# Idle matmuls in TensorE's waits, from the first memset to the first exponential of an attention and expert kernel

## The chip, the cores and the metric

One core of one Trainium2 chip runs the whole program. The time is device time in microseconds (us) of one execution. TensorE (PE) does matrix products; VectorE (DVE), ScalarE (ACT) and GpSimd (POOL) do elementwise work, copies and reductions; SyncE (SP) issues DMA transfers. Each engine runs its own list of instructions in order and waits on semaphores.

## The reference

Four sequences of 512 tokens with 128 channels pass one transformer layer:

```python
x = x + attn(layernorm(x))        # 16 heads of 8 channels, q = xWq+bq, k = v = xWk+bk
x = x + moe(layernorm(x))         # 8 experts, the best 2 of each token, 128 -> 512 -> 128
```

Attention is softmax(q k^T / sqrt(128)) v per head over all 512 tokens.

## The kernel before, in words

The attention of a batch has two products with the same scores. One, in the layout token x key, only gives the row maxima: TensorE writes a 128x512 tile of scores to PSUM and VectorE reduces it (64 such tiles a batch: 16 heads by 4 token tiles; maximum m belongs to head m//4, token tile m%4). The maxima are written into the augmented queries (`q_aug`), which are turned again (the job "qr"), so that the second product, in the layout key x token, already holds score minus maximum. ScalarE takes its exponential (`weights`, L769), and TensorE multiplies it with the values (`values`, L1260). All queues are written out by hand: `slots(b)` runs over 16 slots a batch, each with four or five maxima (`score_max` L1211 on PE, `row_max` L860 on DVE), two pairs of score tiles (`score_pair`, L1246), one `values`, and side jobs through the PSUM tile MISC. The experts come after the fourth batch.

Ahead of the first slot stands a front that runs once. In the order of PE's list:

- WARM = 9 matmuls of `ident16` with the first, zeroed part of `q_aug` into the PSUM tile AV (L1379), whose results nobody reads; they wait for the three constants of GpSimd and for the first memset of VectorE (L1093).
- `turn_x` (L1172): four transposes of the normalised first batch `xn`, each waiting for its VectorE instruction (L827). VectorE copies the result to `xT` (L873).
- `project` four times (L1177, 128x256 fp32 each, two records each in the profile). It waits for `s_w` (the four transfers of L335 to L338) and for `xT`. After each pair VectorE adds the bias (`first_add_bias`, L833).
- ScalarE makes the fp16 high parts (`hi_part`, L632: two for k, two for q), VectorE the low parts (`first_lo_part`, L849: k, then q).
- `turn_k` (L1186) and `turn_q` (L1196): 16 transposes of 128x128 fp16 each. `turn_k` waits for ScalarE's second high part and VectorE's first low part, `turn_q` for the two of q. ScalarE copies kT (L637), VectorE qT (L855), each in two halves.
- One transpose of the small rows (L1391), waiting for their DMA.
- `first_score_max(m)` for m = 0, 2, ... 14 (LEAD = 16; L1226): a pair of 128x512 scores with 32 rows of weights, into one of two pairs of PSUM banks. From m = 4 on it waits until the maximum pair before the last is done. VectorE reduces each pair with one instruction (`first_row_max`, L867).
- `fill_misc(("qr", 0, 0))` (L1233), for which the 16 first maxima must be done; ScalarE copies it to `qT1` (L661); then the slots begin, first `score_max` 16, which waits for `km_in[0]`, the transfers of kT into `kTm` (L359), and `score_pair` 0.

On SP's list the transfers of the first batch, the weights wqk and bqk, W1, the small rows, x[1], x[2] and W2 come first, then the spread of kT into kTm (L359), which waits for GpSimd's memset of kTm (L472) and ScalarE's kT. VectorE's list begins with the memsets of `q_aug` (L1093) and `k_aug` (L1094), then the statistics of the first batch (L814), which wait for its transfer. In slot 0, after its five maxima, VectorE also takes the statistics of the second batch (L814 again, then L819 to L822), and goes on with `row_max` 21.

Of the kernel before, what the change touches and what calls it, by code (L numbers as in the profile page):

```python
# [11 lines left out]
F16 = mybir.dt.float16  # L12
# [3 lines left out]
P = 128  # L16
# [4 lines left out]
def preln_attention_moe(nc, x, wq, bq, wk, bk, w_gate, W1, b1, W2, b2, out):  # L21
# [3 lines left out]
    B, N, C = x.shape  # L25
    H, Dh = 16, C // 16
    E, _, F = W1.shape
    T = N // P
    G = H // 4
# [15 lines left out]
    with ExitStack() as ctx:  # L45
        def sb(name, shape, dt):
            return ctx.enter_context(nc.sbuf_tensor(name, shape, dt))

        def psum(name, shape, dt):
            return ctx.enter_context(nc.psum_tensor(name, shape, dt))  # L50

        def sem(name):
            return ctx.enter_context(nc.semaphore(name))
# [6 lines left out]
        ident16 = sb("ident16", [P, P], F16)  # L60
# [4 lines left out]
        two = sb("two", [P, P], F16)  # L65
        thr = sb("thr", [P, E, 4], F32)
        blk = sb("blk", [P, NB, E], F32)
        wqk = sb("wqk", [P, 2 * C], F32)
        bqk = sb("bqk", [P, 2 * C], F32)
        cols = sb("cols", [P, E], F32)  # L70
# [21 lines left out]
        q_aug = sb("q_aug", [P, 2, T, H, 32], F16)  # L92
# [67 lines left out]
        AV = psum("AV", [P, N], F32)  # L160
# [7 lines left out]


        s_const = sem("s_const")  # L170
        s_w = sem("s_w")
        s_rows = sem("s_rows")
        s_wf = [sem("s_w1"), sem("s_w2")]
# [23 lines left out]
        s_aug0 = sem("s_aug0")  # L197
# [42 lines left out]
        LAG = 2  # L240
        LEAD = 16
        QR = [-1, 3, 7, 11]
        WARM = 9
        W_SLOTS = (0, 1, 2, 7, 8, 9, 12, 13)

        def blocks_after(b):
# [557 lines left out]
        def _(dve):  # L804
            chain = [0]

            def link(ins):
                chain[0] += 1
                ins.then_inc(dve_chain, 1)
                dve.wait_ge(dve_chain, chain[0])  # L810
# [272 lines left out]
            def read_grid():  # L1083
# [6 lines left out]
                dve.tensor_copy(thr[:, :, :], thr_i[:, :, :])  # L1090
                link(dve.tensor_copy(blk[:, :, :], blk_i[:, :, :]))

            dve.memset(q_aug[:, 0, :, :, :].rearrange("p t h r -> p (t h r)").bitcast(U32), 0).then_inc(s_aug0, 1)  # L1093
            dve.memset(k_aug[:, :, :, :].rearrange("p t h r -> p (t h r)").bitcast(U32), 0).then_inc(s_aug0, 1)  # L1094
            first_stats(0)
# [71 lines left out]
        def _(pe):  # L1167
            def turn_x(b, dst):

                for t in range(T):  # L1170
                    pe.wait_ge(ln_done[0], T * b + t + 1)
                    last = pe.transpose(dst[:, P * t:P * t + P], xn[:, 0, t, :], ident[:, :])  # L1172
                return last

            def project(t, dst):

                return pe.matmul(dst[:, 256 * (t % 2):256 * (t % 2) + 256], xT[:, P * t:P * t + P], wqk[:, :],  # L1177
                                 start=True, stop=True)

            def turn_k(b, n, dst):  # L1180

                pe.wait_ge(aug_hi, 5 * b + 2)
                pe.wait_ge(aug_lo, 2 * b + 1)
                for g in (2 * n, 2 * n + 1):
                    for t in range(T):
                        last = pe.transpose(dst[:, N * (g % 2) + P * t:N * (g % 2) + P * t + P],  # L1186
                                            k_aug[:, t, 4 * g:4 * g + 4, :].rearrange("p h r -> p (h r)"), ident16[:, :])
                return last

            def turn_q(b, n, dst):  # L1190

                pe.wait_ge(aug_hi, 5 * b + 4)
                pe.wait_ge(aug_lo, 2 * b + 2)
                for g in (2 * n, 2 * n + 1):
                    for t in range(T):
                        last = pe.transpose(dst[:, N * (g % 2) + P * t:N * (g % 2) + P * t + P],  # L1196
                                            q_aug[:, b % 2, t, 4 * g:4 * g + 4, :].rearrange("p h r -> p (h r)"), ident16[:, :])
                return last
# [15 lines left out]
            def first_score_max(m):  # L1214


                if m == 0:
                    pe.wait_ge(kT_done, 1)
                    pe.wait_ge(qT_done, 1)
                if m == 2:  # L1220
                    pe.wait_ge(qT_done, 2)
                if m >= 4:
                    pe.wait_ge(sm_max, m - 2)
                rows_h = slice(32 * (m // 4), 32 * (m // 4) + 32)
                for t in (m % 4, m % 4 + 1):
                    pe.matmul(ST[:, m // 2 % 2, t % 2, :], qT0[rows_h, 0, 0, P * t:P * t + P], kT[rows_h, 0, :],  # L1226
                              start=True, stop=True).then_inc(sm_full, 1)

            def turn_qr(b, g):

                pe.wait_ge(sm_max, SM_N * b + 16 * (g + 1))
                for t in range(T):
                    last = pe.transpose(MISC16[:, P * t:P * t + P],  # L1233
                                        q_aug[:, b % 2, t, 4 * g:4 * g + 4, :].rearrange("p h r -> p (h r)"), ident16[:, :])
                return last
# [28 lines left out]
            def turn_out(b, g):  # L1264

                pe.wait_ge(av_done, G * b + g + 1)
                for t in range(T):
                    last = pe.transpose(MISC[:, P * t:P * t + P], avs[:, g % 2, P * t:P * t + P], ident[:, :])  # L1268
                return last

            def turn_xg(gq):

                pe.wait_ge(xg_in[gq % XR], 16 * (gq // XR + 1))
                for j in range(group_len(gq)):
                    for a in range(2):
                        last = pe.transpose(MISC16[:, P * (2 * j + a):P * (2 * j + a) + P],
                                            xg[:, 4 * (gq % XR) + j, P * a:P * a + P], ident16[:, :])
                return last

            def turn_x2(b):  # L1280

                for t in range(T):
                    pe.wait_ge(ln_done[1], T * b + t + 1)
                    last = pe.transpose(MISC[:, P * t:P * t + P], xn[:, 1, t, :], ident[:, :])
                return last

            def logits(b):

                pe.wait_ge(misc_free, misc_no["x2", b] + 1)
                for t in range(T):  # L1290
                    last = pe.matmul(MISC[:, E * t:E * t + E], x2f[:, P * t:P * t + P], cols[:, :], start=True, stop=True)
                return last
# [55 lines left out]
            def fill_misc(job):  # L1348

                pe.wait_ge(misc_free, misc_no[job])  # L1350
                if job[0] == "x":
                    last = turn_x(job[1], MISC)
                if job[0] == "pr":
                    pe.wait_ge(misc_free, misc_no["x", job[1]] + 1)
                    project(2 * job[2], MISC)
                    last = project(2 * job[2] + 1, MISC)
                if job[0] == "k":
                    last = turn_k(job[1], job[2], MISC16)
                if job[0] == "q":
                    last = turn_q(job[1], job[2], MISC16)  # L1360
                if job[0] == "qr":
                    last = turn_qr(job[1], job[2])
                if job[0] == "out":
                    last = turn_out(job[1], job[2])
                if job[0] == "xg":
                    last = turn_xg(job[1])
                if job[0] == "x2":
                    last = turn_x2(job[1])
                if job[0] == "lg":
                    last = logits(job[1])  # L1370
                if job[0] == "rk":
                    last = rank_tokens(job[1])
                last.then_inc(misc_full, 1)

            pe.wait_ge(s_const, 3)

            pe.wait_ge(s_aug0, 1)
            for _ in range(WARM):
                pe.matmul(AV[:, :], ident16[:, :], q_aug[:, 0, 0, :, :].rearrange("p h r -> p (h r)"), start=True, stop=True)  # L1379
            turn_x(0, SM[0]).then_inc(xT_full, 1)  # L1380
            pe.wait_ge(s_w, 64)
            pe.wait_ge(xT_done, 1)
            for n in range(2):
                project(2 * n, SM[n])
                project(2 * n + 1, SM[n]).then_inc(qk_full, 1)
            for n in range(2):
                turn_k(0, n, SM16[n]).then_inc(kT_full, 1)
            for n in range(2):
                turn_q(0, n, ST16[n]).then_inc(qT_full, 1)
            pe.wait_ge(s_rows, 32)  # L1390
            pe.transpose(MISC[:, 0:NROW], rows[:, :], ident[0:NROW, 0:NROW]).then_inc(misc_full, 1)  # L1391
            for m in range(0, LEAD, 2):
                first_score_max(m)
            fill_misc(("qr", 0, 0))
            for b in range(B):
                for s in slots(b):
# [53 lines left out]
```

## Time and profile before

| | us |
|---|---|
| median of 3 runs | 381.75 (381.08 to 383.67) |
| the profiled execution, its own time | 381.7 |
| its span, first to last instruction | 379.8 |
| outside the span | 1.9 |
| PE busy | 325.0 (86%) |
| DVE busy | 260.3 (69%) |
| ACT busy | 227.1 (60%) |
| POOL busy | 162.0 (43%) |

The profile has a page (busy shares, a view of 40 equal slices of 9.5 us, the costliest groups) and views of the trace: instructions in order of time, waits, the chain piece by piece, and busy time in chosen stretches. All begin at the start of the span. A record of a matmul holds the time until its result has drained, so that records of matmuls that follow each other overlap.

### The profile page before, as it was taken

The page shows a single profiled execution, that of the slowest core. Times are in us where ns is not written, and L with a number is a line of the kernel's source. Part 1 is how long each engine was busy: PE and PEld are TensorE (multiplying, and loading weights), DVE is VectorE, ACT ScalarE, POOL GpSimd, SP SyncE. Part 2 cuts the span into 40 slices and gives each one's busy share as a digit, 9 for nine tenths or more (in the row PEclk, how much of TensorE's full clock was granted, in tenths as well). Part 3 has the DMA queues.
Part 4 walks back from the last instruction along what each step waited for, and adds up shares of the span by engine and source line. Part 5 has one row for each costly group of instructions (what it writes and reads, how often), then busy time and mean ns, then how long its engine had stood idle before and what let it go on. Part 6 is the DMA issues. An engine that isn't in the chain of part 4 may idle for free.

```text
span 379.8 us, 7410 instructions
## 1 busy us (share of the span) xinstructions
PE 325.0 (86%) x2476; PEld 170.3 (45%) x2476; DVE 260.3 (69%) x665; ACT 227.1 (60%) x293; POOL 162.0 (43%) x203
## 2 busy tenths in 40 slices
PE   6767889999989989998998899999989999999700
PEld 2502323323323333333433232323579999999700
DVE  5496779687788788787789988694448544449204
ACT  1406657989757775746777467578836646555300
POOL 4992535311059006309002705004642777774650
PEclk9966999999999999999999999999999999999965
DMA  4989201100010101000110160000243877788114
GB/s 129 334 224 208 40 0 30 28 2 0 0 30 21 36 0 36 22 1 2 28 29 7 51 215 10 3 2 28 79 144 115 255 247 245 235 253 304 51 52 155
DMA packets 32839, 34.67 MB, mean 91 GB/s; under 512 B 3098, under 2 KB 23618, under 8 KB 32804
## 3 DMA queue, kind: packets, MB, share of 16 engines
q1 hardware_dynamic: 30308, 29.06, 26.5%
q0 software_dynamic: 2496, 5.15, 4.2%
q8 instruction: 21, 0.34, 0.4%
q14 instruction: 14, 0.11, 0.1%
HBM read 10.69 MB, written 9.25 MB: 53 GB/s over the span
## 4 chain that ended last, share of the span: by engine, by line
PE 60%; DVE 26%; issue 4%; ACT 4%; DMA 2%; POOL 2%; POOLq 0%; DVEq 0%; SPq 0%; ACTq 0%
DVE q_aug L860 15%; PE AV L1260 13%; PE SM L1211 11%; PE ST L1332 10%; PE ST L1246 8%; PE ST L1314 3%; PE ST L1315 2%; PE ST L1316 2%; DVE q_aug L867 2%; DVE stats L814 2%; PE MISC L1268 2%; ACT qT L661 1%; PE MISC L1233 1%; DVE x L1022 1%; ACT probs L769 1%
## 5 line engine op out<-in xcount | busy, mean ns | idle before, releaser
L860 DVE TENSOR_REDUCE q_aug<-SM 128x1 f16<-128x512 f32 x240 | 153.5, 688 | 41.6 <-PE SM L1211 40.5
L769 ACT ACTIVATE probs<-ST 128x1024 f32<-128x1024 f32 x128 | 126.1, 1022 | 51.1 <-PE ST L1246 50.8
L1211 PE MATMUL SM<-kTm,qT 128*128 128x512 f16 x240 | 84.4, 389 | 14.0 <-DVE q_aug L860 8.7
L1246 PE MATMUL ST<-qT,kTm 128*128 128x512 f16 x256 | 76.4, 384 | 5.0 <-ACT qT L661 4.9
L558 POOL DMA_INDIRECT xs<-x2s,pos x32 | 31.7, 991 | 88.4 <-DVE pos L973 79.8
L1260 PE MATMUL AV<-probs,v_aug 128*32 128x512 f32 x512 | 68.2, 605 | 0.2 <-ACT probs L769 0.2
L1211 PEld LDWEIGHTS SM<-kTm,qT 128*128 128x128 f16 x240 | 19.9, 97 | 95.0 <-DVE q_aug L860 87.7
L1012 DVE TENSOR_TENSOR w<-ST,wblk 128x512 f32<-128x512 f32 x46 | 31.7, 691 | 37.9 <-PE ST L1316 36.7
L568 POOL DMA_INDIRECT yt<-w,dest x46 | 44.7, 972 | 20.3 <-issue 12.8
L1332 PE MATMUL ST<-w 128*128 x368 | 50.9, 282 | 0.0
L685 ACT ACTIVATE w<-w 128x512 f32<-128x512 f32 x46 | 29.0, 630 | 36.3 <-DVE w L1012 35.1
L1332 PEld LDWEIGHTS ST<-w 128*128 128x128 f32 x368 | 44.7, 192 | 0.1
L1246 PEld LDWEIGHTS ST<-qT,kTm 128*128 128x128 f16 x256 | 24.0, 98 | 33.3 <-issue 10.1
L1314 PE MATMUL ST<-xgT,wblk 128*128 128x128 f16 x184 | 33.2, 219 | 0.8 <-issue 0.5
L1316 PE MATMUL ST<-xgT,wblk 128*128 128x128 f16 x184 | 33.2, 219 | 0.0
L1315 PE MATMUL ST<-xgT,wblk 128*128 128x128 f16 x184 | 33.2, 219 | 0.0
L462 POOL TENSOR_TENSOR x<-xt,att 128x128 f32<-128x128 f32 x16 | 7.0, 456 | 40.1 <-DVE att L881 40.0
L661 ACT ACTIVATE qT<-MISC 128x512 f16<-128x512 f16 x16 | 9.6, 598 | 24.3 <-PE MISC L1233 24.3
L1022 DVE SCALAR_TENSOR_TENSOR x<-probs,wgt,x 128x128 f32<-128x128 f32 x32 | 9.0, 345 | 15.9 <-DMA probs<-yt 15.8
L1314 PEld LDWEIGHTS ST<-xgT,wblk 128*128 128x128 f16 x184 | 18.0, 98 | 3.1 <-issue 2.6
L1315 PEld LDWEIGHTS ST<-xgT,wblk 128*128 128x128 f16 x184 | 18.0, 98 | 0.4
L1316 PEld LDWEIGHTS ST<-xgT,wblk 128*128 128x128 f16 x184 | 18.0, 98 | 0.0
(172 smaller groups left out, 368.6 us busy)
## 6 DMA issues: line engine op xcount, KB each, us to landing
wblk<-wpk SPq DMA_DIRECT2D x46, 258.0 KB, 2.7
xg<-xs SPq DMA_DIRECT2D x10, 260.0 KB, 3.2
xs<-xg SPq DMA_DIRECT2D x4, 520.0 KB, 8.2
w<-L_ffn_W SPq DMA_DIRECT2D x1, 2048.0 KB, 11.2
kTm<-kT SPq DMA_DIRECT2D x32, 64.0 KB, 2.0
probs<-yt SPq DMA_DIRECT2D x4, 512.0 KB, 4.8
xt<-L_attn_x SPq DMA_DIRECT2D x4, 256.0 KB, 6.3
out<-x SPq DMA_DIRECT2D x4, 256.0 KB
```

The costliest lines, as they stand in the source:

```text
L558: pool.indirect_dma_start(out=xs[b // 2], out_offset=bass.IndirectOffsetOnAxis(ap=pos[:, b, r, t:t + 1], axis=0), in_=x2s[:, t, :], in_off ...
L568: pool.indirect_dma_start(out=yt[f], out_offset=bass.IndirectOffsetOnAxis(ap=dest[:, f, 4 * q + j:4 * q + j + 1], axis=0), in_=ysb[:, gq % ...
L769: act.activation(probs[:, n % 4, :, :], ST[:, n % 2, :, :], ACT.Exp, scale=SCALE).then_inc(exp_done, 1)
L860: dve.tensor_reduce(q_aug[:, b % 2, m % 4, m // 4, 24:25], SM[m % 2][:, :], AX.X, ALU.max, negate=True).then_inc(sm_max, 1)
L1012: dve.tensor_tensor(hb[:, v % 2, :].rearrange("p (c n) -> p c n", c=HC), UP[v % 2].rearrange("p (c n) -> p c n", c=HC), wblk[:, v % RW, 2 ...
L1211: pe.matmul(SM[m % 2][:, :], qT0[:, b % 2, h // 4, P * (m % 4):P * (m % 4) + P], kTm[:, b % 2, h // 4, h % 4, :], start=True, stop=True).t ...
L1246: mm = pe.matmul(ST[:, n % 2, k % 2, :], kTm[:, b % 2, g, k, P * c:P * c + P], qT1[:, g % 2, :], start=True, stop=True)
L1260: last = pe.matmul(AV[32 * j:32 * j + 32, :], v_aug[:, b % 2, c, 4 * g + j, :], probs[:, (2 * u + j // 2) % 4, j % 2, :], start=(c == 0), ...
L1314: pe.matmul(col, wb[:, P * c:P * c + P], xgT[:, gq % 2, j, 0, :], start=True, stop=False)
L1315: pe.matmul(col, wb[:, P * c:P * c + P], xgT[:, gq % 2, j, 1, :], start=False, stop=False)
L1316: last = pe.matmul(col, wb[:, F + P * c:F + P * c + P], xgT[:, gq % 2, j, 0, :], start=False, stop=True)
L1332: last = pe.matmul(dst, hf[:, v % HR, P * c:P * c + P], w2[:, bass.ds(expert[v], 1), P * c:P * c + P].rearrange("p a n -> p (a n)"), start ...
```

## The change

A new tile `busy` (128x512 fp16) is set to 1.0 as VectorE's first instruction, ahead of the memsets of `q_aug` and `k_aug`. A helper `keep_busy(n)` issues n matmuls of it with itself (128 columns of it as weights, 512 moving) into AV, which nobody reads before `values` overwrites it. They stand at these places of PE's list:

```diff
-        WARM = 9
+        WARM = 12
+            dve.memset(busy[:, :], 1.0).then_inc(s_busy, 1)
             dve.memset(q_aug[:, 0, :, :, :]...
+            def keep_busy(n):
+                for _ in range(n):
+                    pe.matmul(AV[:, :], busy[:, 0:P], busy[:, :], start=True, stop=True)
+
+            pe.wait_ge(s_busy, 1)
+            keep_busy(WARM)
             pe.wait_ge(s_const, 3)
-            pe.wait_ge(s_aug0, 1)
-            for _ in range(WARM):
-                pe.matmul(AV[:, :], ident16[:, :], q_aug[:, 0, 0, :, :]..., start=True, stop=True)
             turn_x(0, SM[0]).then_inc(xT_full, 1)
+            keep_busy(2)
             pe.wait_ge(s_w, 64)
             pe.wait_ge(xT_done, 1)
             for n in range(2):
                 project(2 * n, SM[n])
                 project(2 * n + 1, SM[n]).then_inc(qk_full, 1)
+            keep_busy(8)
             for n in range(2):
                 turn_k(0, n, SM16[n]).then_inc(kT_full, 1)
             for n in range(2):
                 turn_q(0, n, ST16[n]).then_inc(qT_full, 1)
+            keep_busy(2)
             pe.wait_ge(s_rows, 32)
             pe.transpose(MISC[:, 0:NROW], ...).then_inc(misc_full, 1)
             for m in range(0, LEAD, 2):
+                if m >= 4:
+                    keep_busy(3)
                 first_score_max(m)
+            keep_busy(4)
             fill_misc(("qr", 0, 0))
```

The warm-up matmuls now wait for the new memset alone, and no longer for the constants. Everything behind the last line is as before.

## Rows read from the trace of the kernel before

**Rows 1.** The page's view of 40 slices: granted TensorE clock, in tenths of full speed.

```profile
PEclk9966999999999999999999999999999999999965
```

**Rows 2.** The chain that ended last, in order of time: start, us, what.

```profile
8.97 3.77 PE SM L1177 x8
...
14.98 1.86 PE SM L1186 x16
...
27.73 1.24 DVE q_aug L867
```

**Rows 3.** Timeline of PE: start, us, instructions [idle before, and what ended it].

```profile
2.13 4.00 PE L1379 MATMUL AV<-q_aug,ident 128*128 128x512 f16 x9 [2.13 <-DVE q_aug L1093]
6.85 1.24 PE L1172 MATMUL SM<-ident,xn 128*128 128x128 f32 x4 [0.72 <-DVE xn L827]
8.97 3.75 PE L1177 MATMUL SM<-wqk,xT 128*128 128x256 f32 x8 [0.88 <-DVE xT L873]
14.98 1.86 PE L1186 MATMUL SM<-ident,k_aug 128*128 128x128 f16 x16 [2.26 <-DVE k_aug L849]
...
20.62 0.60 PE L1226 MATMUL ST<-kT,qT 32*128 32x512 f16 x2 [0.73 <-DVE q_aug L867]
...
24.18 2.16 PE L1226 MATMUL ST<-kT,qT 32*128 32x512 f16 x4 [0.27 <-DVE q_aug L867]
...
29.11 0.58 PE L1233 MATMUL MISC<-ident,q_aug 128*128 128x128 f16 x4 [1.49 <-DVE q_aug L867]
...
35.80 0.59 PE L1246 MATMUL ST<-qT,kTm 128*128 128x512 f16 x2
...
45.65 1.03 PE L1177 MATMUL MISC<-wqk,xT 128*128 128x256 f32 x4
...
47.60 0.40 PE L1233 MATMUL MISC<-ident,q_aug 128*128 128x128 f16 x4
...
58.59 0.61 PE L1186 MATMUL MISC<-ident,k_aug 128*128 128x128 f16 x8
```

**Rows 4.** Busy time by stretch: PE, PEld, DVE, ACT, POOL, granted clock, DMA share, GB/s.

```profile
18.50:21.50 3.00, 1.92 (x7) 0.39 (x7) 2.86 (x3) 0.74 (x3) 2.78 (x11) 1.00 1.04 286
22.00:28.00 6.00, 4.89 (x10) 0.50 (x8) 5.81 (x6) 0.00 (x0) 5.94 (x3) 0.50 0.72 186
35.50:38.50 3.00, 2.02 (x14) 0.45 (x11) 2.93 (x12) 2.69 (x4) 1.51 (x3) 1.00 1.25 204
```

**Rows 5.** Timeline of DVE, same columns as the timeline of PE.

```profile
1.07 0.91 DVE L1093 MEMSET q_aug<- 128x1024 uint32 x1 [1.07 <-PEq L1440]
...
3.72 0.87 DVE L814 BATCH_NORM_STATS2 stats<-xt 128x6 f32<-128x128 f32 x4 [0.67 <-DMA xt<-L_attn_x]
...
5.45 0.11 DVE L1097 MEMSET k_aug<- 128x64 f16 x1 [0.17 <-issue]
6.45 1.11 DVE L827 TENSOR_SCALAR xn<-xt,mv,rstd 128x128 f32<-128x128 f32 x4 [0.89 <-POOL rstd L451]
...
15.18 0.69 DVE L849 TENSOR_TENSOR q_aug<-qkf,q_aug 128x512 f16<-128x512 f32 x1 [0.35 <-ACT q_aug L632]
17.74 1.49 DVE L855 COPY qT<-ST 128x1024 f16<-128x1024 f16 x2 [1.86 <-PE ST L1196]
19.33 9.64 DVE L867 TENSOR_REDUCE q_aug<-ST 128x2 f16<-128x1024 f32 x8
...
33.17 2.09 DVE L860 TENSOR_REDUCE q_aug<-SM 128x1 f16<-128x512 f32 x3 [0.59 <-PE SM L1211]
```

**Rows 6.** Timeline of ACT, same columns.

```profile
29.74 0.60 ACT L661 ACTIVATE qT<-MISC 128x512 f16<-128x512 f16 x1 [10.49 <-PE MISC L1233]
```

**Rows 7.** Timeline of SP's queue, same columns: transfers issued.

```profile
17.14 7.02 SPq L359 DMA_DIRECT2D kTm<-kT  x8
```

**Rows 8.** DMA issues: size of each, median us from issue to landing.

```profile
kTm<-kT SPq DMA_DIRECT2D x8, 64.0 KB, 3.2
...
bqk<-L_attn_bk SPq DMA_DIRECT2D x1, 64.0 KB, 5.7
```

More of the change, by code:

```diff
@@ L67, in preln_attention_moe @@
         blk = sb("blk", [P, NB, E], F32)
+        busy = sb("busy", [P, N], F16)
         wqk = sb("wqk", [P, 2 * C], F32)
@@ L170, in preln_attention_moe @@
         s_const = sem("s_const")
+        s_busy = sem("s_busy")
         s_w = sem("s_w")
@@ L1373, in fill_misc @@
                 last.then_inc(misc_full, 1)
+            def keep_busy(n):
[3 more added lines that the diff above has]
+            keep_busy(WARM)
             pe.wait_ge(s_const, 3)
-            pe.wait_ge(s_aug0, 1)
-            for _ in range(WARM):
-                pe.matmul(AV[:, :], ident16[:, :], q_aug[:, 0, 0, :, :].rearrange("p h r -> p (h r)"), start=True, stop=True)
             turn_x(0, SM[0]).then_inc(xT_full, 1)
+            keep_busy(2)
             pe.wait_ge(s_w, 64)
```

## The prediction

> **What bounds the kernel now.** I read the page's slices first, and of them the clock. It is near full everywhere but in the two slices from 19 to 38 us [rows 1], so whatever this change can give lies at the front; all its edits lie there too. Then the chain, piece by piece: from the projections (3.77) over the turning of k and q to the eight first maxima (the last of which takes 1.24), one engine hands to the next and nothing runs ahead [rows 2]. Last the timelines, for what each step takes and what ended the wait before it.
>
> They show two stretches of slow TensorE. The granted clock is 0.50, the level of 1.2 GHz, in all of 22 to 28, and 1.00, the level of 2.4 GHz, from 35.5 on [rows 4]. Before 18.5 the clock view shows full speed, but the durations say otherwise: nine warm-up matmuls of 512 columns take 4.00 us, 0.42 from one to the next; the four projections take 3.75, where two of the same kind take 1.03 at 45.65; sixteen transposes of k_aug take 1.86, where eight take 0.61 at 58.59 [rows 3]. That is the half clock, from the start until about 18.4. What PE did: it worked 4.00 us, then waited 0.72, 0.88 and 2.26 us with work between [rows 3]. The pair of scores at 20.62 takes 0.60 and is fast, the four at 24.18 take 2.16 and are slow again [rows 3]; ahead of the fall PE worked 1.92 of 3.0 us, with 32 rows of weights only, and waited for VectorE [rows 3, 4].
>
> **What the change does, part by part.** I sum against the profiled execution: 379.8 span and 1.9 outside it, 381.7 in all, within 0.1 of the median of the runs (381.75).
>
> *The new memset.* It is not in the trace. Bounds: 0.11 (the 64 columns of L1097) and 0.91 (the memset of L1093) [rows 5]. It has 512 columns of half the width; I take half of the latter, 0.45. It moves the two memsets behind it, whose cover is the 0.67 that VectorE waits for the first batch [rows 5]: path cost 0, at the upper end 0.24.
>
> *Warm-up.* Twelve matmuls begin at about 1.07 + 0.45 + 0.15 = 1.7, and at 0.42 each, all slow, they end at 6.8. `turn_x` begins at 6.85, when the first part of xn is there [rows 3]. So even at half clock they cost 0 (0.1 with the slow memset), and PE is then never free for long from 1.7 to 8. My central assumption is that the clock rises in this time, ahead of the projections.
>
> *turn_x and its two idle matmuls.* xn comes in four parts until 6.45 + 1.11 = 7.56 [rows 5], so at full clock the transposes end near 7.85, not 8.1. The bias weights land at 2.78 + 5.7, about 8.5 [rows 8], so of this no more than 0.35 can be had; the copy of xT ends at 8.6 and the projections begin at 8.7 in place of 8.97: **0.25**. The two idle matmuls (0.43 at full, 0.85 at half clock) stand beside VectorE's copy.
>
> *Projections.* Four at full clock: two take 1.03 [rows 3], 0.86 without the drain, so 0.86 + 1.03 = 1.89 in place of 3.75: **1.86**. ScalarE's and VectorE's work behind them keeps its length and comes earlier.
>
> *Eight idle matmuls* take 8 x 0.215 = 1.7 at full clock (half of the 0.42 above) in a wait of 2.26 [rows 3]: 0. At half clock 3.4, and 1.1 would stand out.
>
> *Turning k and q.* The queries' low part ends at 15.87 [rows 5], 0.9 after turn_k began. Sixteen transposes of k at full clock take 0.44 + 0.61 = 1.05, those of q as much, the first half of q 0.6. In the old time scale q begins at 16.05, its first half is there at 16.65, VectorE copies both halves (1.49 [rows 5]) until 18.1, and the first maximum begins at about 18.2 in place of 19.33: **1.15**. The two idle matmuls, the small rows' transpose and the first pair (0.60) end by then too.
>
> *The first maxima* (L867) are 8 in 9.64, 1.205 each, without a gap [rows 5]: VectorE is the bound even at PE's half clock, and a faster PE gives 0 here. What the idle matmuls cost: PE has per pair 2 real and 3 idle, 5 x 0.215 = 1.08 at full clock, less than 1.205, and two pairs of banks lie between them: 0. The cover is 0.13 thin, but a pair need be ready only a whole reduction later. The four behind the last pair have 2.4 us of reductions as cover.
>
> *From the last first maximum to the slots.* At 29.1 all is slow again. I walk the order of the list, times from the end of the maxima (28.97). Then: qr transposes at 0.14, 0.58 long, copy to 1.37, pair 0, `score_max` 17, pair 1, and so on; the fifth row maximum ends at 33.17 + 2.09 = 35.26, 6.29 after the start [rows 3, 5, 6]. At full clock: transposes 0.40 [rows 3], copy (0.60 [rows 6]) to 1.18, pair 0 to 1.66, tile 17 there at 2.04; VectorE takes maxima 17, 18, 19, 20 from 2.06 on at 0.69 each (four are 2.76): 4.82. **1.47.** Behind that VectorE's statistics stand on the chain at any clock.
>
> Sum: 0.25 + 1.86 + 1.15 + 1.47 = 4.73 earlier at about 35.3, where before is back at the full clock. From there I find nothing tied to the old time, so it lasts to the end: 381.7 - 4.7 = **377.0**. Both ends of the unknown parts: the memset and the warm-up together can cost 0.3, and the copies and releases that I add up are good to some 0.3 a stage, 1.0 in all; so 375.8 to 378.3 for this case.
>
> The Trainium skill ("TensorE: Matmul & The Clock Gate", on the HAM clock gate) has a rule that speaks against so much: the penalty of the ramp is less than 1% of a typical kernel's span. By it no more than 3.8 of 379.8 us could come back, an estimate of 377.9 at best. The rows here have the half clock twice, before 18.4 and from 22 to 35, so I hold to the sum.
>
> **The rivals.**
>
> *The clock rises but doesn't hold.* At full clock the idle matmuls are short: the warm-up may end near 5.7, and PE then waits 1.1 for xn and again for xT; at the end of the maxima it waits over 1 us for the last reduction. Against: in 35.5 to 38.5 PE works 2.02 of 3.0 us and keeps the full clock [rows 4]. For: in 18.5 to 21.5 it worked 1.92 and lost it, though with 32 rows only [rows 3, 4]. If the projections are slow again, 1.86 is lost and perhaps 0.4 of the idle eight comes on top: 379.3. If the fall comes only behind the maxima, 1.47 is lost: 378.5.
>
> *The saved time is taken by a transfer.* `score_max` 16 needs the first four kTm transfers. Before, eight are issued from 17.14 to 24.16, 3.2 to landing each [rows 7, 8]: the first four are down at about 23.9, the last at 27.4. The new need is 29.4 - 3.3 = 26.1. Free by 2 us, and the issue comes earlier as well, though W2's transfer stands ahead of it. If all eight had to be waited for, 1.3 is given back: 378.3.
>
> *The idle matmuls don't raise the clock, and PE becomes the bound* (the other side). For: the old warm-up worked 4.00 us in a row, and the projections 2.8 us later were still slow [rows 3]; the new one lasts 5.1 on a constant tile. If PE is at half clock during the first maxima, each pair costs it 5 x 0.43 = 2.15 against 1.205 of VectorE: 0.94 for each of six pairs, 5.6. With 1.1 from the idle eight and 0.4 each from the twos and the four that is 7.5: 389. It decides from the point where 5 matmuls take more than 1.205, 0.24 each. Against: the 32 transposes from 14.98 on, in a row, were followed by fast scores, so dense work does raise it [rows 3]. A half of this, the clock late by some pairs, gives 382 to 384.
>
> **How the numbers follow.** Forecast 0.64; clock doesn't hold (378.5 to 379.5) 0.18; transfer or another fixed time takes a part (378 to 379.5) 0.10; the other side 0.08. A measurement of this kernel tells about 1% (3.8 us), from 377.9 to 385.6. Of the forecast's 0.64 some 0.53 lies below 377.9, and 0.05 of the others: faster 0.58; same 0.35; slower 0.07. The range, 375.6 to 379.8, holds the forecast's case and most of the two partial ones and leaves out the other side.
>
> **What would show it.** The projections in about 1.9 and ending near 10.6; k's transposes in 1.0; the first maxima from about 16.1 and still 1.205 each without gaps; pairs of scores at 0.60; VectorE's 240 maxima of L860 beginning at 26.5 or so; the granted clock 1.00 in both slices where it was 0.6. Wrong would be: projections of 3.7, pairs of 1.03 with PE busy without a pause between maxima, a wait for DMA ahead of L1211, or a total that differs though the front is 4.7 shorter.

## The result, and the profile after

| | before | after |
|---|---|---|
| median, us | 382.19 (8 runs, 381.08 to 383.76) | 378.13 (8 runs, 377.26 to 380.8) |
| profiled execution, its own time | 381.7 | 377.26 |
| its span | 379.8 | 375.4 |

The ratio is 0.9884, 95% interval 0.9849 to 0.9918: 4.1 us less, where 4.7 and 377.0 were forecast. The profiled execution after is the fastest of its eight (the median lies 0.87 above it), the one before lies 0.5 below its median; the two profiles differ by 4.4. A run more than 1.5% above the fastest of its kernel is set aside as slow; in what follows that is one of e1 (384.82) and one of the kernel before (538.06).

Two of the three stretches of [rows 4], after the change (same columns). The clock is full in both stretches:

```profile
18.50:21.50 3.00, 3.00 (x13) 0.69 (x11) 3.00 (x4) 0.62 (x3) 2.72 (x11) 1.00 1.06 290
22.00:28.00 6.00, 5.01 (x24) 1.61 (x24) 4.58 (x5) 0.68 (x2) 5.94 (x3) 1.00 0.57 133
```

PE's timeline after, to be laid beside [rows 3]:

```profile
1.51 4.61 PE L1381 MATMUL AV<-busy 128*128 128x512 f16 x12 [1.51 <-DVE busy L1095]
6.82 1.01 PE L1175 MATMUL SM<-ident,xn 128*128 128x128 f32 x4 [0.69 <-DVE xn L829]
7.66 0.59 PE L1381 MATMUL AV<-busy 128*128 128x512 f16 x2
8.79 1.99 PE L1180 MATMUL SM<-wqk,xT 128*128 128x256 f32 x8 [0.54 <-DMA bqk<-L_attn_bk]
10.63 1.89 PE L1381 MATMUL AV<-busy 128*128 128x512 f16 x8
13.05 1.05 PE L1189 MATMUL SM<-ident,k_aug 128*128 128x128 f16 x16 [0.54 <-DVE k_aug L851]
...
22.84 0.60 PE L1229 MATMUL ST<-kT,qT 32*128 32x512 f16 x2
23.37 0.82 PE L1381 MATMUL AV<-busy 128*128 128x512 f16 x3
24.12 0.60 PE L1229 MATMUL ST<-kT,qT 32*128 32x512 f16 x2
...
26.21 0.38 PE L1236 MATMUL MISC<-ident,q_aug 128*128 128x128 f16 x4 [0.51 <-DVE q_aug L869]
```

Some of the twelve warm-up matmuls are fast already (4.61 for twelve, where nine took 4.00), the projections take 1.99 for 3.75, the transposes of k 1.05 for 1.86. The projections are now let go by the last bias transfer and no longer by `xT`. Between the pairs of scores at 22.84 and 24.12, 1.28 apart, PE has no pause at all: two scores and three idle matmuls fill that whole time.

VectorE's timeline after, beside [rows 5]:

```profile
0.97 0.48 DVE L1095 MEMSET busy<- 128x512 f16 x1 [0.97 <-PEq L1452]
...
16.40 9.66 DVE L869 TENSOR_REDUCE q_aug<-ST 128x2 f16<-128x1024 f32 x8 [0.38 <-PE ST L1229]
...
28.14 2.54 DVE L862 TENSOR_REDUCE q_aug<-SM 128x1 f16<-128x512 f32 x4 [0.60 <-PE SM L1214]
```

The first maxima begin at 16.40 for 19.33 and last as long as before; the fifth maximum behind them ends at 30.68 for 35.26. That is 4.58 earlier, and 4.4 of it is left at the end of the span.

### The profile page after: what moved, and what is told of

The parts are those of the page before. It is cut to its first block, busy times and chain, and to the rows that moved or that the text cites. A ratio compares the mean times of both kernels' runs of the same rounds, so it can differ in the third digit from the quotient of the medians.

```text
span 375.4 us, 7485 instructions
## 1 busy us (share of the span) xinstructions
PE 325.0 (87%) x2513; PEld 169.9 (45%) x2513; DVE 260.8 (69%) x666; ACT 226.8 (60%) x293; POOL 162.5 (43%) x203
## 4 chain that ended last, share of the span: by engine, by line
PE 59%; DVE 26%; issue 5%; ACT 4%; DMA 3%; POOL 2%; SPq 0%; POOLq 0%; DVEq 0%; ACTq 0%
DVE q_aug L862 15%; PE AV L1263 13%; PE SM L1214 11%; PE ST L1335 10%; PE ST L1249 8%; PE ST L1317 3%; PE ST L1318 3%; PE ST L1319 3%; DVE q_aug L869 2%; DMA bqk<-L_attn_bk 2%; DVE stats L816 2%; PE MISC L1271 2%; ACT qT L663 1%; PE MISC L1236 1%; DVE x L1024 1%
## 5 line engine op out<-in xcount | busy, mean ns | idle before, releaser
L1214 PE MATMUL SM<-kTm,qT 128*128 128x512 f16 x240 | 83.2, 383 | 14.5 <-DVE q_aug L862 9.1
L1249 PE MATMUL ST<-qT,kTm 128*128 128x512 f16 x256 | 75.3, 379 | 5.2 <-ACT qT L663 5.1
```

Of the source, the lines that this page charges most:

```text
L1214: pe.matmul(SM[m % 2][:, :], qT0[:, b % 2, h // 4, P * (m % 4):P * (m % 4) + P], kTm[:, b % 2, h // 4, h % 4, :], start=True, stop=True).t ...
L1249: mm = pe.matmul(ST[:, n % 2, k % 2, :], kTm[:, b % 2, g, k, P * c:P * c + P], qT1[:, g % 2, :], start=True, stop=True)
```

## The experiments

All edits are against the changed kernel, and only those parts of it are named that differ. "Measured" gives the median of the experiment's runs, its ratio to the kernel before and the 95% interval of that; the kernel before, on the same chip, had medians from 382.2 to 382.4.

**e1_warm_only, e2_no_maxima, e3_maxima_only: which of the idle matmuls count.**

```diff
# e1: all 36 behind the warm-up out       # e2: only these out
-            keep_busy(2) / (8) / (2)
-                if m >= 4:
-                    keep_busy(3)
-            keep_busy(4)
# e3: only the last two edits kept; the old warm-up at its old place
-            keep_busy(WARM)
-            keep_busy(2) / (8) / (2)
+            pe.wait_ge(s_aug0, 1)
+            for _ in range(9):
+                pe.matmul(AV[:, :], ident16[:, :], q_aug[:, 0, 0, :, :]...)
```

> The changed kernel with the twelve early warm-up matmuls alone; the other 36 idle matmuls are out. Theory (the clock must be raised and then held through the waits): the clock rises before 8 us, PE then works little until the projections, and the clock falls again, at the latest during the first maxima; projections in 2 or in 3.7 us by where it falls, exponentials start late. 379.5 to 382. Rival (the warm-up does it all, the rest is ornament): the clock stays 1.00 from the warm-up on, the projections take 2.0 and the total is that of the changed kernel, 378.1.

> The changed kernel without the three idle matmuls ahead of each pair of maxima and the four behind the last. Theory: the front is as in the changed kernel (first maximum at about 16.4), the clock falls during the first maxima, these keep 1.21 each, and behind them 1.5 us are lost, as the walk of the list gave: 379.6. Rival (the idle matmuls only raise the clock and it holds by the real work): no difference, 378.1.

> The reverse: the old nine warm-up matmuls at their old place and none of the idle ones ahead of the first maxima; only the three per pair and the four behind. Theory: the projections and turnings are slow as before (first maximum at 19.3), the clock has risen by then and is held, and 1.5 us come back behind the maxima: 380.7. Rival (idle matmuls at half clock make PE the bound): if the clock isn't up when the maxima begin, each of the six pairs costs up to 0.94 more until it rises, 382 to 386.

Measured: e1 380.02 (ratio 0.9947, 0.9916 to 0.9978), e2 378.88 (0.9937, 0.9904 to 0.9969), e3 386.34 (1.0111, 1.0055 to 1.0167). The stretches of e2:

```profile
6.00:18.50 12.50, 9.52 (x64) 5.32 (x63) 7.79 (x13) 5.18 (x7) 11.23 (x5) 1.00 0.96 305
19.00:32.00 13.00, 10.16 (x24) 2.15 (x25) 9.91 (x11) 4.03 (x8) 10.86 (x11) 0.50 0.91 214
```

So in e2 the front is as after, and the clock falls in the first maxima as in the kernel before. Its span is 376.9, 1.5 more than after; 0.2 of that is a later front, so the idle matmuls in the maxima are worth 1.3 in these two profiles. The medians are only 0.75 apart, and the intervals overlap: the 1.3 is shown by the profiles and not by the times.

In e1's profiled run the projections too were fast (1.97) with the warm-up alone, and its span, 376.3, is even below e2's. So no profile shows a gain of the 2, 8 and 2 idle matmuls between the warm-up and the maxima. The times hint at one: the other 11 runs of e1 lie from 378.2 to 382.6, with 4 below 379.5, e2's from 378.4 to 381.9, with 7 of 12 below it. That the longer runs of e1 are those in which the front was slow again was not seen in a profile, and the two intervals overlap.

e3 is the surprise. It was to bring 1.5 and costs 4.2. (Its warm-up begins at 2.67, not at 2.13, as the new memset still stands ahead of it.) PE's timeline from the projections on, then VectorE's in the maxima:

```profile
8.98 3.10 PE L1180 MATMUL SM<-wqk,xT 128*128 128x256 f32 x8 [0.88 <-DMA bqk<-L_attn_bk]
14.34 1.87 PE L1189 MATMUL SM<-ident,k_aug 128*128 128x128 f16 x16 [2.26 <-DVE k_aug L851]
16.00 1.91 PE L1199 MATMUL ST<-ident,q_aug 128*128 128x128 f16 x16
...
18.10 1.88 PE L1229 MATMUL ST<-kT,qT 32*128 32x512 f16 x4
...
21.31 1.03 PE L1229 MATMUL ST<-kT,qT 32*128 32x512 f16 x2
22.27 1.46 PE L1381 MATMUL AV<-busy 128*128 128x512 f16 x3
23.66 1.03 PE L1229 MATMUL ST<-kT,qT 32*128 32x512 f16 x2
```

```profile
22.45 1.23 DVE L869 TENSOR_REDUCE q_aug<-ST 128x2 f16<-128x1024 f32 x1 [0.84 <-PE ST L1229]
24.80 1.23 DVE L869 TENSOR_REDUCE q_aug<-ST 128x2 f16<-128x1024 f32 x1 [1.12 <-PE ST L1229]
```

A pair comes every 2.35, VectorE waits 1.12 ahead of each maximum: PE is the bound, the mechanism of the forecast's other side. And the clock does not come back for all that work:

```profile
14.50:36.50 22.00, 22.00 (x76) 7.12 (x74) 11.83 (x11) 3.36 (x8) 15.28 (x18) 0.50 1.01 227
```

PE is busy in 22.00 of 22.00 us at a granted clock of 0.50. "Dense work raises it", the forecast's argument against this rival, rested on the 32 transposes from 14.98 on, which fast scores followed in the kernel before. Here the same 32 transposes from 14.34 on are followed by slow scores (1.88 for four, 1.03 at full clock). So that argument does not hold as a rule. The projections of this profile take 3.10 and not 3.75: the old warm-up had raised the clock here, and it fell to 0.50 at about 9.7, while they ran.

**e4_six_a_pair, e5_two_a_pair: what an idle matmul costs.**

```diff
-                    keep_busy(3)
+                    keep_busy(6)      # e4; in e5 keep_busy(2)
```

> Six idle matmuls a pair in place of three. Theory (idle matmuls cost nothing only while 2 real and n idle ones take less than VectorE's 1.205): 8 x 0.215 = 1.72 a pair, PE is the bound, six pairs lose 0.51 each less what the banks hold back, 2.5 to 3.1 in all: 380.6 to 381.2, with gaps of 0.5 between VectorE's first maxima. Rival (idle matmuls are free at any number, the queue absorbs them): 378.1.

> The changed kernel with two idle matmuls a pair in place of three. In the changed kernel the last first maxima start 1.285 apart, which is PE's own period (0.53 for the pair, 0.75 for three idle ones until the next pair): PE is there the bound by a little. Theory: with two the period of PE is 1.07, VectorE takes the maxima back to back at 1.14, the stage is 0.4 shorter, and the clock holds: 377.7. Rival (the third is what holds the clock): it falls during the maxima, 1.5 are lost behind them: 379.

Measured: e4 382.11 (0.999, 0.9965 to 1.0016), 4.0 more than after. Its chain in the maxima, start, us, what:

```profile
20.51 0.53 PE ST L1229 x2
21.04 1.40 PE AV L1381 x6
22.44 0.53 PE ST L1229 x2
```

The chain runs through PE alone, 1.93 a pair and not the 1.72 of 8 x 0.215. In this profile the eight maxima take 13.26 from the start of the first to the end of the last, 3.6 more than the 9.66 of after. That is the mechanism of the 4.0 in the medians; the profiled run, with 383.87 the longest of its twelve (span 381.9), has more on top, whose cause is open.

e5: 378.85 (0.9866, 0.9822 to 0.9911), not the 377.7 expected, with single runs from 376.94 to 380.53. In its profiled run the clock fell at about 19.6, and two idle matmuls a pair were then the bound, at 1.93 a pair:

```profile
20.45 1.03 PE L1229 MATMUL ST<-kT,qT 32*128 32x512 f16 x2
21.41 1.03 PE L1381 MATMUL AV<-busy 128*128 128x512 f16 x2
22.37 1.03 PE L1229 MATMUL ST<-kT,qT 32*128 32x512 f16 x2
```

```profile
20.00:29.50 9.50, 9.50 (x25) 1.90 (x23) 6.12 (x6) 0.00 (x0) 9.17 (x9) 0.50 0.75 188
```

Again PE is busy without a pause, and the clock stays at 0.50. The same number a pair held the clock in e8 below, so this one profile doesn't show that the third idle matmul is needed; that stays open.

**e6_rows_32, e10_warm_rows_32: how much of the array works.**

```diff
# e6, in the maxima                       # e10, the warm-up
-                    keep_busy(3)
+                    for _ in range(3):   # e10: range(WARM)
+                        pe.matmul(AV[:, :], busy[0:32, 0:P], busy[0:32, :], start=True, stop=True)
```

> The changed kernel with the three idle matmuls a pair on 32 rows of weights (a quarter of the array) in place of 128, as the real pairs have. Theory A (the clock follows what part of the array works, which the long half clock of the kernel with maxima idles alone speaks for, where PE had no pause at all): the clock falls during the maxima, PE's period rises to 2.1 or so, and the time to 384 or more. Theory B (the clock follows only whether PE has work): it holds, the change between forms of 0.1 is saved, and the maxima are at 1.14: 377.7.

> The changed kernel with the twelve warm-up matmuls on 32 rows of weights in place of 128; as long, and with as few pauses. Theory A (the clock follows what part of the array works): it doesn't rise before the projections, these take 3.7 and the eight idle ones behind them 3.4, of which 1.1 stand in front of turn_k: about 381.5. Theory B (it follows only whether PE has work): as the changed kernel, 378.1.

Measured: e6 379.67 (0.9925, 0.9887 to 0.9963), e10 380.08 (0.9952, 0.9924 to 0.9981), against 378.14 for the changed kernel beside e10. The direction is that of theory A both times, and its sizes were too large. But e6 does not test what it was made for. Its edit changed more than the rows of weights, as PE's timeline shows:

```profile
19.63 0.39 PE L1229 MATMUL ST<-kT,qT 32*128 32x512 f16 x1 [0.31 <-DVE q_aug L869]
19.64 0.38 PE L1404 MATMUL AV<-busy 32*128 32x512 f16 x1
```

The real matmul, on another 32 of the 128 rows, and the idle one run at the same time. So the five of a pair take less time than before, and PE has a pause of 0.31 ahead of each pair: in 18.50 to 21.50 it is busy 2.38 of 3.00 us, where after it was 3.00 of 3.00. The clock fell at about 21.6, and whether for the rows or for the pauses is open. e10 is free of that. In it PE worked without a pause from 1.51, and was still slow behind it:

```profile
1.51 5.29 PE L1385 MATMUL AV<-busy 32*128 32x512 f16 x12 [1.51 <-DVE busy L1095]
6.83 1.15 PE L1175 MATMUL SM<-ident,xn 128*128 128x128 f32 x4
7.78 1.06 PE L1381 MATMUL AV<-busy 128*128 128x512 f16 x2
8.88 2.61 PE L1180 MATMUL SM<-wqk,xT 128*128 128x256 f32 x8
```

The two idle matmuls at 7.78 take 1.06; in every profile with the warm-up on 128 rows and these two, they take 0.59. The clock rose in the middle of the projections (2.61). So in this profile twelve matmuls on 32 rows did not raise it, where twelve on 128 rows did in all nine profiles that have them. It is one profile of e10; its twelve runs, 378.5 to 382.7, stand against 377.3 to 379.8 of the six beside it.

**e7_zeros: whether the numbers matter.**

```diff
-            dve.memset(busy[:, :], 1.0).then_inc(s_busy, 1)
+            dve.memset(busy[:, :], 0.0).then_inc(s_busy, 1)
```

> The changed kernel with the idle tile set to zeros instead of ones. Theory (what the numbers are doesn't matter to the clock): as the changed kernel, 378.1, clock raised before the projections. Rival (products of zeros don't raise it, which would explain why the old warm-up on a zeroed tile did nothing): projections of 3.7 us, PE the bound in the maxima, 386 or more.

Measured: 378.57 (0.9867, 0.9826 to 0.9908), 377.52 to 380.89: not to be told from ones. Its profiled execution is among the longer ones, and it shows the forecast's first rival at work:

```profile
1.24 5.07 PE L1381 MATMUL AV<-busy 128*128 128x512 f16 x12 [1.24 <-DVE busy L1095]
7.09 1.00 PE L1175 MATMUL SM<-ident,xn 128*128 128x128 f32 x4 [0.78 <-DVE xn L829]
7.93 0.59 PE L1381 MATMUL AV<-busy 128*128 128x512 f16 x2
9.17 3.64 PE L1180 MATMUL SM<-wqk,xT 128*128 128x256 f32 x8 [0.64 <-DMA bqk<-L_attn_bk]
12.60 1.98 PE L1381 MATMUL AV<-busy 128*128 128x512 f16 x8
```

```profile
6.20:9.20 3.00, 1.58 (x8) 0.71 (x7) 1.80 (x5) 0.88 (x1) 1.79 (x2) 1.00 0.54 190
9.50:12.70 3.20, 3.20 (x9) 2.27 (x9) 0.69 (x1) 0.00 (x0) 3.20 (x1) 0.50 1.04 396
```

The first fence is its timeline of PE, the second its stretches. The transposes and the two idle ones are fast, so zeros did raise the clock; then it fell to 0.50 at about 9.4, soon after the start of the projections (3.64), and rose again behind them. This execution took 380.89. The length of PE's waits does not decide this alone: here it waited 0.78 and 0.64 ahead of the transposes and the projections and lost the clock, in e6's profile it waited 1.43 and 1.01 at the same two places and kept it (projections 1.99).

**e8_bias_apart, e9_filled: a better version; e11_changed_again beside it.**

```diff
# e8
-            sp.dma_start(bqk[...], bq / bk ...).then_inc(s_w, 16)
+            sp.dma_start(bqk[...], bq / bk ...).then_inc(s_wb, 16)
-            dve.wait_ge(s_w, 64)
+            dve.wait_ge(s_wb, 32)
-            pe.wait_ge(s_w, 64)
+            pe.wait_ge(s_w, 32)
-                    keep_busy(3)
+                    keep_busy(2)
# e9: e8, and zeros as idle tile, WARM = 13, keep_busy(4) behind turn_x,
+                    keep_busy(4 if m == 4 else 2)
-            keep_busy(4)
+            keep_busy(7)
             fill_misc(("qr", 0, 0))
```

> Two idle matmuls a pair, and the two bias rows on a semaphore of their own, for which only VectorE's addition waits: the projections no longer wait for the transfer of bk, which let them go at 8.75 in the changed kernel, 0.2 after xT was there. Theory: projections start at 8.6, 0.2 earlier than with two a pair alone (0.4 in runs where bk is late), and the addition finds the bias there: 377.4. Rival (bias is then what the addition waits for, or the projections meet the 2 MB transfer of W1): no difference to two a pair alone.

> Bias apart and two a pair, and the places filled where profiles so far saw the clock fall: zeros as idle tile (its memset took 0.27 in place of 0.48, so PE begins 0.2 earlier), 13 warm-up matmuls for 12, four for two behind turn_x, four ahead of the third pair, seven for four behind the last. Theory (what separates a run of 377 from one of 380 is whether the clock falls once on the way): the slower runs go, all near 376.5 to 377.5, median 377. Rival (the level depends on where in its own rhythm the chip is, and no filling of waits helps): a spread of 376.4 to 379.5 as before, median 378.

> The changed kernel once more, beside the two others on the same chip. Theory: two groups of runs again, most at 377.3 to 378.5 with the clock held, some at 380 to 381 with one fall, median 378.1.

Measured: e8 377.99 (0.9849, 0.9809 to 0.989), e9 377.07 (0.9878, 0.9839 to 0.9917; 376.4 to 379.91), e11 378.14 (0.9896, 0.9861 to 0.9932). The chain of e8 in the maxima:

```profile
21.13 0.81 DVE q_aug L870
21.93 0.32 issue
22.26 0.81 DVE q_aug L870
```

Here a maximum begins every 1.13, for 1.285 after: VectorE takes them back to back, and all eight take 9.15 for 9.66.

```profile
16.59 9.15 DVE L870 TENSOR_REDUCE q_aug<-ST 128x2 f16<-128x1024 f32 x8 [0.38 <-PE ST L1230]
```

Its projections begin at 9.02, not at the 8.6 expected, since x came later in this execution; `xT` lets them go. The transfer of bk took 6.7 us here, issued at 2.78, so it landed at about 9.5: kept on `s_w` it would have held them until then. VectorE's addition needs it after the first projections and did not wait for it. PE's timeline of e9:

```profile
7.59 1.03 PE L1382 MATMUL AV<-busy 128*128 128x512 f16 x4
8.63 1.97 PE L1181 MATMUL SM<-wqk,xT 128*128 128x256 f32 x8
10.43 1.89 PE L1382 MATMUL AV<-busy 128*128 128x512 f16 x8
...
25.50 0.38 PE L1237 MATMUL MISC<-ident,q_aug 128*128 128x128 f16 x4
```

In e9 the qr transposes begin at 25.50, in the changed kernel at 26.21. The medians of e9 and e11 are 1.07 apart, but the intervals against the kernel before overlap: the profile shows the version shorter, the times don't settle it. e9 still has a run of 379.91, so the filled waits did not take all such runs away; what is left in them wasn't seen in a profile. e9 puts seven edits together, and none of them is priced by itself.

## Why the prediction was right, and where steps of it missed

- *Warm-up and memset*: 0.48 for the 0.45 taken, hidden; the clock rose ahead of the projections, as assumed.
- *Rows 1* were read too briefly: the last two slices, at 6 and 5, are low as well (5 and 5 after). No edit reaches them.
- *Start of the projections* 8.79 for 8.7: 0.18 gained for 0.25. The bias transfer took 6.0 and not 5.7, and it is the releaser. This was also a lucky profile: in the five others with the same front (e2, e4, e5, e6, e11) the transfer took up to 6.8, and the projections began from 8.96 to 9.60, where they began at 8.97 before. This gain is in none of those five.
- *Projections* 1.99 for 1.89; from their start to `turn_k` it is 1.75 gained for 1.86.
- *Turning*: from `turn_k` to the first maximum 3.35 (16.40 less 13.05), for 4.35 before: 1.00 for 1.15. The forecast let the two idle matmuls, the small rows' transpose and the first pair end before VectorE's copies do. They did not: VectorE waited 0.38 for that pair. Without the two idle matmuls (e1) it is 3.21 (16.16 less 12.95), so they cost 0.14, where the forecast had 0.
- *First maxima*: 0 gained, as forecast, but for a reason that the forecast had wrong. It took PE's need as 5 x 0.215 = 1.08 and VectorE as the bound. PE needs 1.28: idle matmuls on 128 rows and scores on 32 rows alternate, and a pair has two such changes (0.75 from three idle ones to the next pair where 3 x 0.215 is 0.65, and 0.53 for two scores where 0.43). PE is the bound in the last pairs: 1.285 each, where e8 shows 1.13 with two idle ones. "A faster PE gives 0 here" was wrong too: with the clock up and two idle ones the eight maxima take 9.15 for 9.64 before. The third idle matmul takes those 0.5 back, so two wrong zeros cancelled.
- *Behind the maxima*: 4.62 from their end to the fifth maximum for 4.82 forecast and 6.29 before: 1.67 for 1.47. The last four maxima took 2.54 in a row, not four times 0.69. So this gain was forecast too small, which makes up for part of the gains forecast too large. e2, where the clock falls, lost 1.3 of span here.
- Sum 4.58 for 4.73; 4.4 of span. Of the 1.1 between 377.0 and the median of 378.13, 0.3 lies between the forecast and the profiled execution and 0.87 between that one and the median. Part of this lies in single long runs: the two slowest of the eight (379.9 and 380.8) have a mean granted clock of 0.967 and 0.966, the others 0.972 to 0.977. e7's profile has 0.967 and shows what such a run can be, a fall at the start of the projections. That those two fell at the same place was not seen.
- *The chances*: 0.58 stood on a time more than 1% below the kernel before. The interval, 0.9849 to 0.9918, holds 0.99, so that is not decided.
- *The first rival* (the clock rises but doesn't hold) is probably no alternative to the forecast but a share of its runs: 379.3 was worked out for it, and e7's run took 380.89. *The transfer* rival didn't happen: `score_max` 16 did not wait for `km_in`. *The other side* didn't happen in the changed kernel, yet it is real: e3 is the same idle matmuls met by a slow clock, and costs 4.2. The forecast's argument against it, that dense work raises the clock, failed in e3 and e5.
- *The skill's rule.* The Trainium skill, "TensorE: Matmul & The Clock Gate" (on the HAM clock gate), puts the cost of the ramp at under 1% of a typical kernel's span. For the first ramp this case agrees: up to the first maximum 2.93 us came back (19.33 less 16.40), 0.8% of 379.8. The 1% is passed only with the second slow stretch, behind a fall of the clock: 4.4 of 379.8, or 1.2%.

## What to carry to other kernels

Idle matmuls pay where the path runs through TensorE work at the half clock, and the clock must be up before that work begins. Where the clock is low, the idle matmuls are themselves at half speed and can become the bound. So put them ahead of a stage, and test the stage's period with its real and its idle matmuls at both levels. Measure that period from a trace, with the changes between forms of matmul in it, and don't multiply a single duration.

One profile shows one execution, so look at the spread of the runs as well. A mechanism that works in most runs moves the median by less than one profile shows. The mean granted clock of a run helps only in part, since the view shows full clock until its first recorded change: runs of the kernel before with a mean of 0.975 to 0.977 took 381.8 to 383.1 us, those with 0.960 took 380.9 to 381.7, those with 0.940 383.6 to 384.3. So the kernel before has several patterns, and its profile here shows one of them (0.960).

## What the runs showed of the hardware

- PE can be busy for 22.00 us of 22.00 at a granted clock of 0.50 (e3: first 32 transposes on 128 rows, then two of five matmuls on 32 rows of weights), and 9.50 of 9.50 in e5 (two of four on 32 rows). The same 32 transposes, in 3.5 us, were followed by the full clock in the kernel before.
- After twelve warm-up matmuls on 32 rows PE was still slow (e10: 1.06 for two idle matmuls), after twelve on 128 rows it was fast (0.59 for those two; in e1, which lacks them, transposes of 1.01). That matmuls on 32 rows count for less to the clock fits this, and the long half clock of e3 and e5; it rests on one profile of e10 and is not shown beyond it.
- Two matmuls on different 32 rows of weights run at the same time (e6: starts at 19.63 and 19.64, 0.39 and 0.38 long).
- The values did not matter: a tile of zeros raised the clock as one of ones did (e7, e9: two and four idle matmuls behind the warm-up in 0.59 and 1.03).
- A memset of the same 128x512 fp16 tile takes 0.27 with zeros and 0.48 with ones; the profile shows the first as 128x256 of 32 bits.
- Going from matmuls on 32 rows to matmuls on 128 rows and back costs about 0.1 each way at the full clock: two scores take 0.53 until the next idle one and three idle ones 0.75 until the next score, where twice and three times 0.215 are 0.43 and 0.65.
